# Routed experts over sorted rows in tile pairs instead of all experts over all tokens

## The diff under test

Experts are computed for the chosen (token, expert) pairs alone.

- Routing, now in five steps (`router`, `choose`, `rank`, `place`, `gates`), makes in addition a position for each of the 1024 pairs of a batch: pairs are sorted by expert, and each expert's rows begin at a multiple of 128, in at most 15 tiles (`NTL`). `rank` is 14 small matmuls on PE that count the pairs ahead of each one; `place` on DVE makes positions and, for each tile, the offset of its expert's weights. For batch 0 the steps lie in the last attention group, one unit or more apart; for batch 1 between the tiles of batch 0.
- Normalised rows, each with its own number as column 257, are scattered by POOL to `xs_d` in DRAM (`sort_x`: eight indirect DMAs per batch, 128 rows each) and loaded back in three pieces (`load_xs`). `xs_d` is filled with zeros beforehand (`fill_xs`, two DMAs of 1.97 MB).
- The tiles are worked in pairs, eight per batch, through four stages of one bank each: `tx` (transposes of the rows; copy on ACT, low part on DVE), `th` (first layer, Gelu on ACT), `tt` (transposes, copy on ACT, low part on DVE), `ty` (second layer, copy on ACT). In one iteration of the list stand `tx` of a pair, `th` of the pair before, `tt` and `ty` of the ones before those. PE takes the address of the weights from registers, loaded at each `tx` from `texp`.
- Results are scattered by POOL to `ys_d` by row number (`scatter_y`, one DMA per tile), loaded back whole for a batch and added with the two gates (`combine`), and stored in two halves per batch.
- All expert weights now stay in SBUF (`EWT`), loaded and split once, during the attention; two of the three slots of the stacked keys and queries lie in the same room.
- The shared first layer of batch 1 (`h` 4 to 7) and the shared second layer (`y`, by quarters) are placed between the tiles. `sums` and `norm` of the last group stand ahead of `oproj_part`.

```diff
-            if g == DVE_ENDS and r == 9:
+            if g == DVE_ENDS and r == 11:
                 todo += [("sums", g)]
-            if g == DVE_ENDS and r == 10:
+            if g == DVE_ENDS and r == 12:
...
-        if r == 10:
+        if r == 9:
             todo += [("norm2", 0)]
-        if r == 14:
+        if r == 12:
             todo += [("xpose2", 0)]
-        if 17 <= r <= 20:
-            todo += [("logits", 0, r - 17)]
-        if r == 22:
-            todo += [("router", 0)]
+        if 14 <= r <= 17:
+            todo += [("logits", 0, r - 14)]
+        for at, kind in ((18, "router"), (20, "choose"), (22, "rank"), (23, "place"), (25, "gates")):
+            if r == at:
+                todo += [(kind, 0)]
...
+    later = [("h_part", i // 4, i % 4 // KT, i % KT) for i in range(8, 16)]
+    steps += later[:4] + [("h", 0), ("h", 1)] + later[4:]
+    steps += [("sums", NG - 1), ("norm", NG - 1), ("oproj_part", 1), ("h", 2), ("h", 3), ("oproj", 1)]
+    with_group = {(0, 0): [("stats2", 1, t) for t in range(4)] + [("var2", 1)],
+                  (0, 1): [("y", 0, 0)], (0, 2): [("norm2", 1), ("y", 0, 1)], (0, 3): [("y", 0, 2), ("xpose2", 1)],
+                  (0, 4): [("y", 0, 3)] + [("logits", 1, t) for t in range(4)], (0, 5): [("router", 1)],
+                  (0, 6): [("choose", 1), ("rank", 1)], (0, 7): [("place", 1)], (0, 8): [("h", 4), ("gates", 1)],
+                  (0, 9): [("h", 5)], (0, 10): [("h", 6)],
+                  (1, 3): [("combine", 0, 0)], (1, 4): [("combine", 0, 1)], (1, 7): [("h", 7)],
+                  (1, 9): [("y", 1, 0), ("y", 1, 1)], (1, 10): [("y", 1, 2), ("y", 1, 3)]}
+    for b in range(B):
+        for i in range(NGR + 3):
+            steps += [(kind, NGR * b + i - d) for d, kind in enumerate(("tx", "th", "tt", "ty")) if 0 <= i - d < NGR]
+            steps += with_group.get((b, i), [])
+    steps += [("combine", 1, 0), ("combine", 1, 1)]
...
+    chunks_last = [[2 * g, 2 * g + 1] for g in range(4)] + [[10, 11], [14, 15], [18, 19], []]
+    chunks_between = [[]] * 4 + [[8, 9], [12, 13], [16, 17], [20, 21]]
...
+            def fill_xs():
+                sp.wait_ge(blank_ready, 1)
+                src = blank.rearrange("p (o c) -> p o c", o=1).broadcast_to([P, NTL, XW])
+                for b in range(B):
+                    sp.dma_start(xs_d[b].rearrange("(n p) c -> p n c", p=P), src).then_inc(xs_filled[b], 16)
...
+            for i in range(len(LOADS)):
+                load_xs(0, i)
+            copy_x(1)
+            for i in range(len(LOADS)):
+                load_xs(1, i)
...
+                for q in range(NGR * b + NGR - YR, NGR * b + NGR):
+                    sp.wait_ge(ys_stored[q % YR], ys_count(q))
+                if b:
+                    sp.wait_ge(combined, 2)
+                src = ys_d[b][NTL * P:, :].rearrange("(k p t) d -> p k (t d)", k=2, t=4)
+                for i in range(2):
+                    sp.dma_start(yk[:, 2 * i:2 * i + 2, :], src[:, :, i * N:(i + 1) * N]).then_inc(yk_loaded[i], 16)
+                for i in range(2):
+                    sp.wait_ge(combined, 2 * b + i + 1)
+                    t = 4 * b + 2 * i
+                    sp.dma_start(ot[:, b, 2 * i:2 * i + 2, :], x_sb[:, t:t + 2, :]).then_inc(stored, 16)
...
+            def sort_x(b):
+                pool.wait_ge(pos_ready, b + 1)
+                pool.wait_ge(xs_filled[b], 16)
+                pool.wait_ge(ids_ready, 2 * b + 2)
+                for k, rows_k in enumerate((xnf[:, 4 * b * XW:4 * (b + 1) * XW], xq[b])):
+                    if k:
+                        pool.wait_ge(x_copied[b], 16)
+                    for t in range(4):
+                        at = pos[:, b, 4 * k + t:4 * k + t + 1]
+                        pool.indirect_dma_start(xs_d[b], bass.IndirectOffsetOnAxis(at, 0),
+                                                rows_k[:, t * XW:(t + 1) * XW], None).then_inc(x_sorted[b], 16)
+            def scatter_y(q):
+                pool.wait_ge(y_out, q + 1)
+                for j, i in enumerate(tiles_of(q)):
+                    pool.indirect_dma_start(ys_d[q // NGR], bass.IndirectOffsetOnAxis(sidx[:, q // NGR, i:i + 1], 0),
+                                            ys[q % YR][:, j * D:(j + 1) * D], None).then_inc(ys_stored[q % YR], 16)
...
+            for q in range(4):
+                scatter_y(q)
...
+            sort_x(1)
+            for q in range(4, 2 * NGR):
+                scatter_y(q)
...
+            def group(kind, q):
+                w = width(q)
+                if kind == "tx":
+                    act.wait_ge(x_turned, q + 1)
+                    if q >= 2:
+                        act.wait_ge(h_done, q - 1)
+                    elif q == 0:
+                        act.wait_ge(ring_full, ring_at[("oproj", 1)] + 1)
+                    act.activation(xb[q % 2][0][:, 0:w], bank[0][:, 0:w], ACT.Copy).then_inc(x_hi, 1)
+                elif kind == "th":
+                    act.wait_ge(h_done, q + 1)
+                    if q >= 2:
+                        act.wait_ge(h_turned, q - 1)
+                    act.activation(hs[q % 2][:, 0:w], bank[1][:, 0:w], ACT.Gelu).then_inc(gelu_done, 1)
...
+            def place(b):
...
+                ring_wait(("rank", b))
+                dve.tensor_copy(rk, ring_bank(("rank", b))[:, 0:40]).then_inc(slot_empty(("rank", b)), 1)
...
+                dve.tensor_copy(pos[:, b, :], tiles_f(b)).then_inc(pos_ready, 1)
...
+            def group(kind, q):
+                w = width(q)
+                if kind == "tx":
+                    dve.wait_ge(x_hi, q + 1)
+                    i, last = tiles_of(q)[0], tiles_of(q)[-1] + 1
+                    rows_of = (xgv[:, i:last] if i < XV else xgp[:, i - XV:last - XV])[:, :, D]
+                    dve.tensor_tensor(sidx[:, q // NGR, i:last], rows_of, spare[:, i:last], ALU.max)
+                    hi, lo = xb[q % 2]
+                    dve.tensor_tensor(lo[:, 0:w], bank[0][:, 0:w], raw(hi[:, 0:w]), ALU.subtract).then_inc(x_lo, 1)
                 else:
...
+                    dve.wait_ge(h_hi, q + 1)
+                    hi, lo = hb[q % 2]
+                    dve.tensor_tensor(lo[:, 0:w], bank[2][:, 0:w], raw(hi[:, 0:w]), ALU.subtract).then_inc(h_lo, 1)
...
+            def weights(n, w, kt):
+                at = expert_at[n] + w * 2 * N + kt * D
+                return [EWf[:, bass.ds(at + u * N, D)] for u in range(2)]
+            def load_experts(q):
+                b, ts = q // NGR, tiles_of(q)
+                expert_at.extend(nc.values_load_multi_w_load_instructions(
+                    texp[0:1, b, ts[0]:ts[-1] + 1], engines=[mybir.EngineType.PE], min_val=0, max_val=EXPERT * (NE - 1),
+                    skip_runtime_bounds_check_because="a count of at most NE - 1 times EXPERT")[1])
+            def group(kind, q):
+                b, ts = q // NGR, tiles_of(q)
+                if kind == "tx":
+                    if q % NGR == 0:
+                        pe.wait_ge(texp_ready, b + 1)
+                    load_experts(q)
+                    for i, (lo, hi) in enumerate(LOADS):
+                        if lo == ts[0]:
+                            pe.wait_ge(xs_loaded[i], 16 * (b + 1))
+                    if q == 0:
+                        pe.wait_ge(h_free[0], 1)
+                    else:
+                        pe.wait_ge(x_lo, q)
+                    for j, i in enumerate(ts):
+                        for kt in range(KT):
+                            c0 = j * D + kt * P
+                            r = pe.transpose(bank[0][:, c0:c0 + P], xg[i][:, kt * P:(kt + 1) * P], ident[:, :])
+                    r.then_inc(x_turned, 1)
+                elif kind == "th":
+                    pe.wait_ge(x_lo, q + 1)
+                    if q == 0:
+                        pe.wait_ge(w_split, NCH)
+                    else:
+                        pe.wait_ge(gelu_done, q)
+                    for j, i in enumerate(ts):
+                        for kt in range(KT):
+                            c0 = j * D + kt * P
+                            r = product(bank[1][:, j * D:(j + 1) * D], [x[:, c0:c0 + P] for x in xb[q % 2]],
+                                        weights(b * NTL + i, 0, kt), kt == 0, kt == KT - 1)
+                    r.then_inc(h_done, 1)
...
+                else:
+                    pe.wait_ge(h_lo, q + 1)
+                    if q:
+                        pe.wait_ge(y_out, q)
+                    for j, i in enumerate(ts):
+                        for kt in range(KT):
+                            c0 = j * D + kt * P
+                            r = product(bank[3][:, j * D:(j + 1) * D], [h[:, c0:c0 + P] for h in hb[q % 2]],
+                                        weights(b * NTL + i, 1, kt), kt == 0, kt == KT - 1)
+                    r.then_inc(y_done, 1)
...
+                elif st[0] == "rank":
+                    b = st[1]
                     ring_wait(st)
...
+                    pe.wait_ge(order_consts, 15)
```

(64 more changed lines are left out.)

408 lines of the change are left out of this document (246 added, 162 removed).

## The program it belongs to

```
x = x + attention(layernorm(x), ctx)                 # 16 heads of 16
u = layernorm(x)
shared = (silu(u @ sw1) * (u @ sw3)) @ sw2           # 256 -> 512 -> 256
s = sigmoid(u @ router_w.T)
idx = top_k(s + router_bias, 2)
gates = s[idx] / sum(s[idx])
h = gelu(u @ ew1[e]);  y_e = h @ ew2[e]              # eight experts, 256 -> 256 -> 256
x = x + shared + sum over the two chosen of gates * y_e
```

## Where the time went without the edit

| | us |
|---|---|
| median of three runs (375.1 to 378.64) | 377.39 |
| the profiled execution's own time | 377.48 |
| its span, first to last instruction | 375.7 |

### Its profile

The page is one execution under the profiler, slowest core; times in us unless marked ns, Lnnn a source line. Parts: engine busy times, 40 slices in busy tenths (PEclk is TensorE's granted clock), DMA queues, the critical chain, the costliest instruction groups (busy, mean ns, idle before and its releaser), DMA issues.

```text
span 375.7 us, 7081 instructions
## 1 busy us (share of the span) xinstructions
PE 358.6 (95%) x2704; PEld 223.4 (59%) x2704; DVE 275.9 (73%) x424; ACT 223.8 (60%) x405; POOL 133.9 (36%) x176
## 2 busy tenths in 40 slices
PE   5878998999999999999999999999999999999996
PEld 2665565333333333333643454489899998989985
DVE  5767988799999999999589418075577865755455
ACT  5553446698899899989578977622243341524422
POOL 5032475013053353425244243000277664026700
PEclk9998999799999999999999999999999999999999
DMA  7679990015060615234100200020032332003301
GB/s 274 258 253 337 305 352 6 2 64 170 9 226 5 202 32 145 90 93 142 56 9 1 63 4 2 2 58 2 0 110 86 87 86 84 0 2 112 114 1 56
DMA packets 21610, 36.62 MB, mean 97 GB/s; under 512 B 5684, under 2 KB 14516, under 8 KB 19892
## 3 DMA queue, kind: packets, MB, share of 16 engines
q1 hardware_dynamic: 21576, 36.17, 29.6%
HBM read 27.15 MB, written 7.34 MB: 92 GB/s over the span
## 4 chain that ended last, share of the span: by engine, by line
PE 85%; DVE 5%; ACT 3%; DMA 3%; SPq 1%; issue 1%; ACTq 0%
PE psum L1073 42%; PE psum L1209 18%; PE psum L1136 14%; PE psum L1143 8%; DVE negm L968 3%; DMA PB<-in_ctxT_dram 2%; ACT PB L733 1%; SPq L463 1%; PE psum L1222 1%; DMA qs_d<-SWH 1%; ACT TMP L777 1%; DMA QS<-qs_d 1%; DVE XT L863 1%; PE psum L1192 1%; DVE R L855 1%
## 5 line engine op out<-in xcount | busy, mean ns | idle before, releaser
L968 DVE TENSOR_REDUCE negm<-psum 128x1 f32<-128x1024 f32 x128 | 154.1, 1222 | 15.9 <-PE psum L1143 15.3
L733 ACT ACTIVATE PB<-psum 128x512 f32<-128x512 f32 x256 | 138.4, 598 | 29.1 <-PE psum L1136 20.5
L1143 PE MATMUL psum<-KS,QS 64*128 64x512 f32 x256 | 87.5, 463 | 5.8 <-DMA QS<-qs_d 2.8
L1136 PE MATMUL psum<-QS,KS 64*128 64x512 f32 x256 | 92.1, 458 | 0.4 <-ACT PB L733 0.3
L1209 PE MATMUL psum<-PB,VA 128*17 128x256 f32 x1024 | 81.0, 390 | 2.1 <-ACT TMP L777 2.1
L748 ACT ACTIVATE PB<-psum 128x512 f32<-128x512 f32 x40 | 23.9, 600 | 81.4 <-PE psum L1073 81.4
L1136 PEld LDWEIGHTS psum<-QS,KS 64*128 64x128 f32 x256 | 38.3, 187 | 50.0 <-ACT PB L733 40.0
L640 POOL TENSOR_SCALAR R<-RAW 128x512 fp32r<-128x512 f32 x32 | 20.6, 644 | 99.7 <-PE psum L1073 73.4
L1073 PE MATMUL psum<-XT,R 128*128 128x512 f32 x192 | 46.7, 392 | 0.0
L1209 PEld LDWEIGHTS psum<-PB,VA 128*17 128x17 f32 x1024 | 17.4, 95 | 46.4 <-issue 35.4
L1143 PEld LDWEIGHTS psum<-KS,QS 64*128 64x128 f32 x256 | 35.4, 189 | 12.2 <-DVE negm L968 5.0
(11 more groups left out here) (139 smaller groups left out, 365.5 us busy)
## 6 DMA issues: line engine op xcount, KB each, us to landing
RAW<-in_ew_dram SPq DMA_DIRECT2D x32, 256.0 KB, 2.7
KS<-ks_d SPq DMA_DIRECT2D x24, 256.0 KB
QS<-qs_d SPq DMA_DIRECT2D x48, 128.0 KB
ks_d<-SWH SPq DMA_DIRECT2D x8, 512.0 KB, 4.2
qs_d<-SWH SPq DMA_DIRECT2D x4, 512.0 KB, 4.4
RAW<-in_sw_dram SPq DMA_DIRECT2D x6, 256.0 KB, 2.8
x_sb<-in_x_dram SPq DMA_DIRECT2D x2, 512.0 KB, 5.2
PB<-in_ctxT_dram SPq DMA_DIRECT2D x2, 512.0 KB, 6.0
```

The lines of the kernel that those rows point to most:

```text
L733: act.activation(PB[:, n % PR, i * N:(i + 1) * N], bank[t % 3], ACT.Exp, scale=DK ** -0.5).then_inc(exp_done, 1)
L968: dve.tensor_reduce(negm[:, g % 2, r // QT, r % QT:r % QT + 1], psum[:, k0:k0 + 2, :].rearrange("p a n -> p (a n)"), AX.X, ALU.max, negate ...
L1136: pe.matmul(bank[t % 3], KS[s][rows, j, kp * P:(kp + 1) * P], QS[s][rows, j, :], start=True, stop=True).then_inc(scores_done, 1)
L1143: return pe.matmul(ring_bank(("max", m), half), QS[s][rows, j, qt * P:(qt + 1) * P], KS[s][rows, j, :], start=True, stop=True)
```

## Expected

PE's matmul count in the feed-forward was taken as the bound; start 258.6 + work 80.4 + waits 15 + clock 5 + registers 2 + tail 14 = 375.0, so about 377 us against the median of 377.39, range 360 to 395.

## Measured

Change in run time: -0.75%.

The changed kernel takes 373.1 us (median of 20 runs) where the kernel before, run beside it, takes 375.1 (median of 20). Runs over 1.5% above the quickest of the same kernel, three of these 20 (one of 442.0 us at a granted clock of 0.65), are left out of every ratio, and e2 and e7 were profiled in such a run. The ratio is 0.9925, 95% interval 0.9898 to 0.9953 (of the two medians, 0.9947). The forecast was 377, in a range of 360 to 395. The profiled execution took 370.11 us for a span of 368.4.

The account below looks back on a forecast made before the run.

Parts of the forecast that it names:

- Removed and added work: PE after the output projection: 89.9 us of expert products removed, tiles of 55.8 added; 80.4 us up to the last tile.
- The waits: PE's waits at hand-overs and queue places among the tile pairs, 15.0 us in sum, lower bound 5, upper double.
- GELU's table: Wait for the Gelu table after the shared tiles, twice, 1.8 us.
- The 3.2 at the second pair of batch 1: Wait of `tx` 9 behind `h` 6 on DVE at batch 1's start, no other pair in flight, 3.2 us.
- The clock: Slower PE clock, priced 0.5 to 2 us each, taken as 1.2; 5 us in all.
- the sort of batch 1: From `rank` to batch 1's rows loaded back: 19.4 us against 19.2 of PE work, even, no further wait.
- The start: Tiles begin at 258.6 us, as before, with 2.5 us (0.8 to 4) added in the last attention group.
- Registers: PE's loads and address formation for the tiles' weights, 2 us in all.
- Slow scatters: Rival: POOL and DVE hold each other up, 2.3 us per scatter, 387 us in all; chance 0.17.
- The sequencer: Rival: PE's sequencer paces the tile pairs, 5.4 us instead of 3.7 each, 393 us in all; chance 0.17.
- Covered: Rival: waits shrink to 7 us, one clock dip of 1.5, no register cost, tail 11.5; 361 us; chance 0.28.
- tail: From the last `ty` on PE to the end, serial scatter, loads, combines and store: 14 us (11 to 17), before 3.4.

Follow-up runs that it names:

- e2: Changed kernel with `dynamic_dma_scratch_size` doubled to 2048 and `lower`, `before`, `comb`, `rs` moved into the output bias's rows; ratio to the kernel before 0.9828.
- e7: Changed kernel with e5, e6 and e2 together, and a quarter of batch 0's `y` behind the first pair; ratio to the kernel before 0.9648.
- e1: Changed kernel with `place` of batch 1 right behind `rank`, one iteration earlier; ratio to the kernel before 0.9784.
- e4: Changed kernel with TensorE kept at work by unread products ahead of batch 1's ranks and first two tile pairs; ratio to the kernel before 0.9827.
- e6: e1 with `tx` of batch 1's first pair ahead of `h` 6, and `h` 7, `gates` and shared second layer of batch 1 moved; ratio to the kernel before 0.9773.
- e9: e8 with the tiles' results loaded back in four loads of 256 KB per batch; ratio to the kernel before 0.9499.
- e5: Changed kernel with batch 1's routing one to two iterations earlier, batch 0's shared second layer ahead of it; ratio to the kernel before 0.9665.
- e10: e8 with batch 1's logits in four sixes between the tiles' products, `router` following the last; ratio to the kernel before 0.9473.
- e3: Changed kernel with tile weights at constant addresses, no register loaded (wrong experts' weights, same products); ratio to the kernel before 0.9856.
- e8: e7 with batch 1 sorted ahead of pair 3's scatters, sorted rows loaded sooner, `tx` 9 ahead of `h` 7, `gates` halved; median 356.7 us, ratio to the kernel before 0.9443.

## Review

### Why the prediction was right, and where it was not

**Removed and added work.** Right: PE has 82.0 us to do and not the 113.7 of the earlier trace rows. The 1.6 us above the sum are most likely the drains at the waits, which start-to-start prices leave out: a row of twelve products holds 1.67 us with its drain and 1.52 without. That was not tested.

**The waits.** The sum, 14.8 for 15.0, was better than its parts, and that is luck: three waits came out 2.3 us smaller than forecast, and one that was put at nothing came out 2.1 larger than the one that it hid. The first pair was 1.9 as forecast, `rank` 4.75 for 5.5 with `choose` ending last, as named, `gates` 1.6 for 2.6, GELU's table 1.3 for 1.8. The 3.2 at the second pair of batch 1 didn't appear, and 5.3 for the sorted rows stood in its place. e1 bears this out: with the rows in time, the 3.24 are there.

**The clock.** The sum, 4.9 for 5, came out, but the 1.2 for each of four waits was the author's estimate, and no run shows that price for each. The kernel before has 0.50 behind a wait of 2.78 us. The changed one has 0.50 in three places: from 278 to 281 us, behind no wait; from 292 to 295, behind the 4.75, where twelve products lost 1.2 us (2.71 for 1.52); and from 316 to 322, behind the 3.27. Behind the waits of 1.87 and 1.63 us the clock stayed at 1.00.

**The step that failed** is the sort of batch 1, put as even, 19.4 against 19.2 us. It took 24.0 us from the ranks to the first pair's rows (291.33 to 315.31), and PE was ready for them after 20.7. Four lines of the changed kernel's timeline show the low part ahead of `place`, the first operation of `place`, the first scatter and the first pair:

```profile
296.16 0.69 DVE L1037 TENSOR_TENSOR WH<-psum,WH 128x512 fp32r<-128x512 f32 x1 [2.80 <-ACT WH L792]
296.76 0.19 DVE L992 COPY xn<-psum 128x40 f32<-128x40 f32 x1
...
299.14 0.96 POOL L693 DMA_INDIRECT xs_d<-xn,VA  x1 [8.00 <-DVE VA L1006]
...
315.31 0.99 PE L1244 MATMUL psum<-ident,VA 128*128 128x128 f32 x4 [3.27 <-DMA VA<-xs_d]
```

The scatters, one every 1.26 us for 1.2, the landing, 1.6 for 1.5, and the load with its issue, 2.9 for 3.3, were sized about right. Two terms weren't. `place` gave the positions 7.5 us behind the ranks, where 5 in all were taken: it queued 4.9 us behind a low part on DVE, which itself waited for ACT (in e1, where it doesn't queue, the first scatter comes after 2.9). And POOL paused 2.2 us ahead of the eighth scatter (e2), which no row of before could show. Of the 5.3 us, 3.3 are this wait of the first pair. The other 2.0, at the second pair, wait for the second piece that is loaded back, 771 KB in 5.4 us; the sum had the first piece alone, 257 KB in 2.8.

**The start.** Taken as 258.6, with the attention ending 2.5 us later. The wait at the router was 0.66 us for 1.1, and the ranks 0.43 for 1.4. Yet the last row of the attention on PE began at 240.57, 1.8 us before that of the earlier trace rows at 242.40. The granted clock says why (60 to 75 us, the kernel before, then the changed one):

```profile
60.00:75.00 15.00, 13.92 (x92) 5.14 (x88) 12.27 (x12) 10.98 (x21) 1.83 (x3) 0.77 0.01 2
```

```profile
60.00:75.00 15.00, 13.94 (x122) 5.59 (x123) 14.39 (x14) 13.57 (x27) 4.21 (x20) 1.00 0.01 2
```

The profile of before had a stretch at half clock there (0.50 from 64 to 70 us) and that of after had not (1.00). The change did not take it away: e1, e4 and e6 to e9 have the 0.77 again, and their attention ends 0.7 to 1.5 us later than before, as the two measured terms of 1.1 would have it. In e2, e5 and e10 the clock is down later, at 0.69 to 0.72 from 219 to 242, and the attention ends 3.2 to 4.7 us later than before; e3 is at full clock like the changed kernel's profile. Why these stretches come and go was not tested. The some 3 us of the one at 60 to 75 account for most of what the profiled execution lies below the median of 373.1: the runs about that median had a mean clock of 0.960, this one 0.970, and 15 us at 0.77 make 0.009 of that. Against that median, the forecast is 3.9 too high.

**Registers.** Mis-sized: 2 taken, 0 measured (e3: 3.75 us a pair either way). The run shows only that all of it is hidden, not what one load takes.

**The rivals.** *Slow scatters* is out: of all 46 the median is 0.96 us, the longest 1.28 with DVE at work beside (233.51), where 2.3 was the rival's price, and no other took over 1.06. The earlier trace rows don't show that each of the two engines holds up the other: DVE's operation took 1.06 for 0.17, but POOL's 1.27 is no longer than the mean of its line, 1.28 us over five. *The sequencer* is out by e3. *Covered*, 361 us, was not what the change does, but what it could do: e8, with 2.4 us of waits where it had 7, and with one dip of the clock, took 356.7.

**Where the gain went**, by the two profiles: from its first tile on PE has 82.0 us of work for 113.7, 31.7 less, and the stretch begins 1.7 earlier if the half clock at 60 to 75 is allowed for. Back come 14.8 in waits, 4.9 in clock, and 9.3 in the longer tail (12.7 for 3.4), 29.0 in all. That leaves 4.4 of the 7.3 us between these two spans; the other 2.9 are the half clock. The medians differ by 2.0 only, since the profiled execution of before, 377.48, lies 2.4 above its own, and that of the changed kernel 3.0 below. The clock says most likely why: beside the experiments, the runs of before at about 375 had a mean clock of 0.995 and those at about 377.5 one of 0.985. So the median of before would be a run without the half clock at 60 to 75, that of the changed kernel one with it, and between like runs the change would be worth 4 to 5 us. How often either kernel has that stretch was not followed up. e8 gets back most of the waits and of the clock. The tail stays: from its last tile product to the end e8 takes 13.7 us.

### What to carry to other kernels

Work that is cut out of a full engine comes back as time only as far as its successor's hand-overs are ahead of it, so price a change of this kind by what each queue still has to do before the step that everything waits for, with an in-order engine's unrelated work counted in (here the low part ahead of `place`, which held it for 4.9 us). When a wait is removed and less is gained than it was long, look for the one that it had covered: here the wait for the sorted rows came back in e5, e6 and e7, and the edits added up only when POOL did the sort first, with three other places changed beside it (e8). Compare stretches inside a trace, from one fixed instruction to another, when a stretch elsewhere runs at half clock in some executions (here 0.50 from 64 to 70 us).

### What the runs showed of the hardware that was not expected

- With `dynamic_dma_scratch_size` at 1024 POOL paused for 2.2 us ahead of the eighth of eight scatters in a row, 128 rows of 1028 bytes each, and not ahead of the seven scatters behind it (0.30 us each); at 2048 it was 0.30 ahead of the eighth too (e2, e7 to e10). Why was not shown.
- TensorE's clock fell to half with the engine at work: behind 24 products of 8 columns in a row (2.74 us) it was 0.50 from 276 to 279 in e8, which makes 0.62 for the slice to 280, and that slice had 1.00 when they lay in sixes among wider ones (e10). It doesn't do so each time: where the row stood as in the changed kernel, the clock fell in that one and stayed at 1.00 in e1 to e4 and e6; where it stood earlier (e5, e7 to e9), it fell in all four. With one profile of the sixes, that they kept the clock up is likely and not shown.
- Matmuls whose weights lie at an address from a register ran at the pace of constant ones: 3.75 us for a pair of 24 products and 8 transposes (e3).
